# Mask of the row sums on GpSimd made one item ahead, between the block inverse and the root of the output norm

## What was changed

The mask of item 0 is made ahead of the loop. In pass t POOL no longer makes the mask of item t+3 behind `nk`; it makes that of item t+4 behind the block inverse and ahead of `rstd`. There it waits for the row sums of item t+4 and, as `gm` has one buffer, for ACT to have read the mask of item t+3 (`a_dec`).

```diff
         def _(pool):
             steps = 2 + 2 * (BLK - 2)
 
+            def mask(m, ring):
+
+                pool.wait_ge(rows_in, 16 * (m + 1))
+                wait(pool, a_dec, 4 * m)
+                nc.gpsimd.tensor_tensor(gm[:], gr[:, ring].rearrange("p (u i) -> p u i", u=U), bc(never, 1, U),
+                                        ALU.add).then_inc(g_gm, 1)
+
+            mask(0, 0)
+
             def body(t, r, cx, loop):
                 steady = not isinstance(t, int)
                 m1, mb, m3 = t + AHEAD, t + 2, t
@@ -911,10 +920,6 @@
-                pool.wait_ge(rows_in, 16 * (m1 + 1))
-                wait(pool, a_dec, 4 * m1)
-                nc.gpsimd.tensor_tensor(gm[:], gr[:, (r + 1) % 2].rearrange("p (u i) -> p u i", u=U), bc(never, 1, U),
-                                        ALU.add).then_inc(g_gm, 1)
                 if steady or mb >= 0:
@@ -949,6 +954,7 @@
                     nc.gpsimd.tensor_tensor(tl[:, 1], tl[:, 0].rearrange("p a b -> p b a"), all1, ALU.mult).then_inc(g_blk, 1)
 
+                mask(m1 + 1, r % 2)
                 if steady:
                     pool.wait_ge(d_var, m3 + 1)
                     nc.gpsimd.tensor_tensor(rstd[:], var[:], mhalf[:], ALU.pow).then_inc(g_rstd, 1)
```

## The program it belongs to

```python
mixed = silu(causal_depthwise_conv(einsum('bsh,ch->bcs', x, Wqkv), conv_w))
q, k, v = split(mixed)                      # q, k: 16 heads, v: 32 heads, of 128
beta = sigmoid(b); g = -exp(A_log) * softplus(a + dt_bias)
for t in tokens:                            # per head
    state = state * exp(g[t])
    delta = (v[t] - state.T @ l2norm(k[t])) * beta[t]
    state = state + outer(l2norm(k[t]), delta)
    core[t] = state.T @ (l2norm(q[t]) / sqrt(128))
y = core * rsqrt(mean(core * core) + 1e-6) * norm_w * silu(z)
x = layernorm(x + einsum('bsv,hv->bsh', y, Wout))
x = layernorm(x + x @ (weight * scale_weight).T + bias)
```

## Where the time went without the edit

| | |
|---|---|
| time, median of 3 runs | 2629.11 us (2628.61 to 2630.21) |
| the profiled execution's own time; its span | 2629.19 us; 2627.1 us |
| granted TensorE clock, mean | 0.994 of full speed |
| busy: PE, DVE, POOL, ACT | 97%, 84%, 64%, 59% of the span |
| chain of work that ended last | PE 89%, DMA 4%, DVE 3%, issue 2%, ACT 1% |
| DVE `os<-os,rstd` (L820), 128 times | 213.1 us, 1665 ns each |
| POOL `gm<-gr,cst` (L916), 131 times | 166.1 us, 1268 ns each |
| POOL `rstd<-var,mhalf` (L954), 128 times | 130.2 us, 1017 ns each |
| POOL idle before its block inverse, waiting for a DMA | 445.6 us over 130 times |

### Profiler output for the unedited kernel

The page is one execution under the profiler, slowest core; times in us unless marked ns, Lnnn a source line. Parts: engine busy times, 40 slices in busy tenths (PEclk is TensorE's granted clock), DMA queues, the critical chain, the costliest instruction groups (busy, mean ns, idle before and its releaser), DMA issues.

```text
span 2627.1 us, 78626 instructions
## 1 busy us (share of the span) xinstructions
PE 2535.3 (97%) x23918; PEld 2125.7 (81%) x23918; DVE 2197.2 (84%) x5343; ACT 1550.4 (59%) x5335; POOL 1692.0 (64%) x4565
## 2 busy tenths in 40 slices
PE   4799999999999999999999999999999999999996
PEld 3688888888888888888888888888888888888885
DVE  3788888888888888888888888888888888888888
ACT  2566666656666566665666666656666566665662
POOL 0666666666666666666666666666666666666664
PEclk9999999999999999999999999999999999999998
DMA  3221121211212121121212112121211212122121
GB/s 125 43 51 39 40 51 39 49 43 35 53 39 49 43 46 41 39 50 43 46 41 52 37 42 46 41 51 39 52 35 41 51 38 52 41 43 46 38 49 39
DMA packets 406620, 120.91 MB, mean 46 GB/s; under 512 B 307064, under 2 KB 384712, under 8 KB 406344
## 3 DMA queue, kind: packets, MB, share of 16 engines
q1 hardware_dynamic: 401992, 103.76, 18.3%
q10 hardware_dynamic: 4608, 16.91, 1.7%
HBM read 71.35 MB, written 44.90 MB: 44 GB/s over the span
## 4 chain that ended last, share of the span: by engine, by line
PE 89%; DMA 4%; DVE 3%; issue 2%; ACT 1%; POOL 0%; SPq 0%; ACTq 0%; POOLq 0%; DVEq 0%
PE bank L338 19%; PE bank L332 12%; PE bank L344 10%; PE bank L422 10%; PE bank L356 10%; PE bank L495 7%; PE bank L385 4%; DMA wh<-wall 4%; PE bank L458 3%; PE bank L398 3%; PE bank L414 3%; PE bank L487 2%; PE bank L449 2%; PE bank L466 2%; PE bank L386 1%
## 5 line engine op out<-in xcount | busy, mean ns | idle before, releaser
L945 POOL TENSOR_TENSOR tl<-tl,prod 32x14 f32<-32x14 f32 (+6 forms) x1820 | 533.0, 293 | 142.5
L941 POOL TENSOR_TENSOR prod<-lanes,tl 32x14 f32<-32x14 f32 (+6 forms) x1820 | 487.9, 268 | 142.6
L338 PE MATMUL bank<-xw,wh 128*128 (+1 forms) x2096 | 534.4, 397 | 20.1 <-issue 8.0
L338 PEld LDWEIGHTS bank<-xw,wh 128*128 128x128 f32 x2096 | 376.1, 189 | 92.4 <-issue 17.4
L740 DVE SCALAR_TENSOR_TENSOR cv<-bank,wh,cv 128x256 f32<-128x256 f32 x786 | 366.4, 480 | 59.1 <-ACT cv L563 49.7
L931 POOL TENSOR_TENSOR tl<-lanes,cst 32x256 f32<-32x256 f32 x130 | 109.5, 843 | 445.6 <-DMA lanes<-m_rows 445.6
L563 ACT ACTIVATE ckq<-bank,wh 128x256 f32<-128x256 f32 x262 | 124.0, 473 | 409.1 <-PE bank L338 409.1
L740 DVE SCALAR_TENSOR_TENSOR ckq<-bank,wh,ckq 128x256 f32<-128x256 f32 x786 | 353.7, 478 | 6.7 <-ACT ckq L563 2.1
L344 PE MATMUL bank<-state,kq 128*128 128x256 f32 x1024 | 286.1, 402 | 1.9 <-DVE os L820 1.8
L422 PE MATMUL bank<-xw,wh 128*128 (+1 forms) x1048 | 260.9, 390 | 0.0
L495 PE MATMUL bank<-wo,og 128*128 128x256 f32 x1032 | 245.8, 381 | 0.9 <-DVE og L826 0.9
(11 more groups left out here) (132 smaller groups left out, 5986.5 us busy)
## 6 DMA issues: line engine op xcount, KB each, us to landing
gr<-g_rows SPq DMA_DIRECT2D x132, 256.0 KB, 3.3
m_rows<-mp SPq DMA_DIRECT2D x130, 256.0 KB, 2.3
mp<-cst SPq DMA_DIRECT2D x1040, 4.0 KB, 1.8
tu<-from_lanes SPq DMA_DIRECT2D x1032, 8.0 KB, 1.8
wh<-wall ACTq DMA_DIRECT2D x16, 776.0 KB, 6.3
from_lanes<-tl SPq DMA_DIRECT2D x258, 32.0 KB
lanes<-m_rows SPq DMA_DIRECT2D x130, 32.0 KB, 1.9
wo<-wout ACTq DMA_DIRECT2D x16, 256.0 KB, 2.7
```

Source lines behind the costliest of these rows:

```text
L338: last = nc.tensor.matmul(bank(g, NB, WIN), w[:, n, k, :], xw[:, cx, k, :, :], start=k == 0, stop=k == KT - 1)
L941: nc.gpsimd.tensor_tensor(part, bc(lanes[:, j, j + 1:], 2, j), bc(tl[:, 0, j, 0:j], 1, n), ALU.mult).then_inc(g_step, 1)
L945: nc.gpsimd.tensor_tensor(tl[:, 0, j + 1:, 0:j], tl[:, 0, j + 1:, 0:j], part, ALU.subtract).then_inc(g_step, 1)
```

## Forecast, written ahead of the run

The prediction took PE's wait for DVE's product of `os` with `rstd` to set each pass of about 19.33 us. It summed 0.23 us more for each of 128 passes to 29 us, hence 2658 us, 1.1% slower, range 2598 to 2675.

## On the chip

The kernel now needs 1.3% less time.

The kernel became faster: 2593.78 us, median of 4 runs (2592.83 to 2594.83), against 2629.26 us, median of 4 runs of the kernel before. The ratio is 0.9865, 95% interval 0.9848 to 0.9882: 35.5 us less, or 0.277 us for each of the 128 passes. The profiled span is 2591.0 us, at the same granted clock of 0.994.

A forecast was written before the change was run, and what follows sets the result against it.

The forecast's parts named there:

- the mask holds the product up, and PE waits for the product: DVE's product of `os` with `rstd`: 0.68 us with POOL idle, 1.63 beside the mask; PE's weight load idle 0.31 us for it.
- being ahead none: At ACT's `dec`: the earlier mask gives nothing back, since `dec` wasn't waiting for it.
- the mask's new place delays the root: On POOL: the mask waits for `dec`, runs about 1319.05 to 1320.32, and `rstd` then runs until 1321.31.
- the product would then wait for `nkr`: Behind `rstd`: `nkr`, 0.69 us, holds the product until 1321.98; it ends at about 1322.53, 0.23 us later per pass.
- strongest other way: If `nkr` doesn't hold DVE up: product about 1321.40 to 1322.08, 0.22 us sooner per pass, about 2600 us; faster 0.23.
- The prediction's first step: At the turn of each pass: what ends the product later or sooner moves the whole pass of about 19.33 us.

## Looking back

### Why the prediction had the wrong sign

The prediction was 2658 us, 1.1% slower; the kernel took 2593.78 us, 1.35% faster, just below the range. The main cause of the gain: DVE's product of `os` with `rstd` no longer runs beside the mask on POOL, and so takes 0.69 us instead of 1.63. It ends some 0.29 us sooner in each pass, although `rstd` comes later, and PE had been waiting for it by about as much, 0.31 us in the pass shown before.

- **That the mask holds the product up, and PE waits for the product: right.** With a spare addition of the mask's size put back ahead of the product in the changed kernel, the product took 1.76 us and the kernel 2725.2 us. With the mask made one item ahead but left in its old place, the kernel took 2626.1 us, no different from before (ratio 0.9996, 0.9986 to 1.0006). So the place makes the whole gain and being ahead none, as the prediction said: ScalarE's decay matrix `dec`, which reads the mask, wasn't waiting for it.
- **That the mask's new place delays the root: right.** The mask starts 0.07 us behind the end of `dec`, the root starts at its end, and DVE waits 51.6 us in sum for the root, a wait that the kernel before hadn't.
- **That the product would then wait for `nkr`, the small power operation right behind the root: wrong, and the step that turned the sign.** The prediction held the product up until the end of `nkr`, to end 0.55 us behind it, and so 0.23 us later in each pass than before. But `nkr` ran from 1304.54 to 1305.24, the product from 1304.60 to 1305.29, in its bare 0.69 us. The prediction took it that what the mask's addition and a multiplication of the block inverse did to a DVE operation, a power operation does too. No row bore that out: in the trace of the kernel before, no DVE operation with two SBUF inputs runs beside a power operation. And it is false for them: a 128x4 power operation of 1.01 us put in that place left the product at 0.69 us and the kernel at 2594.6 us, and a 128x14 one of 2.58 us left a copy with both inputs in SBUF at 0.18 us, a copy that took 1.37 beside the mask. Without this step the sum came out at 0.22 us sooner in each pass and about 2600 us: the prediction had this as its strongest other way, and gave a faster kernel a chance of 0.23.
- **The size.** The product's end moved by 0.29 us relative to `dec`, against 0.22 in that other way; most of the difference is that the product started 0.03 us behind the root's end, where the sum had 0.09. The pass got 0.277 us shorter. In the changed kernel the product ends at 1305.29 and PE's weight loads of the projections, which come ahead of its state product, at 1305.31: so the product moved by about as much as PE had waited for it, and an earlier end would have met these loads. That the two ends nearly meet is chance; the prediction had no such limit. The wait of PE for the product that the profile shows fell from 34.9 to 1.6 us, beside a span that is 36.1 us shorter.
- **How far it goes.** The prediction's first step was that an earlier end of the product moves the whole pass. That holds only as long as PE waits for it. With the mask behind the root instead of ahead of it, the product ended 0.42 us sooner still, which by that step is worth some 54 us; the kernel took 2589.2 us, 4.6 us less than the changed one and not clear of the noise, because PE's weight loads of the projections then ran 0.44 us beyond the product's end. The change took nearly all that lay in this wait.

On this the Trainium skill, "SBUF — State Buffer", section "Who interferes with whom", says that a DVE instruction with two SBUF inputs contends with a GpSimd instruction that reads SBUF, and calls the shared port pair an exclusive lock. For the mask the traces agree: the product ended 0.55 us behind the end of the mask that ran beside it. For the power operations they don't: these read SBUF too, and neither the product nor the copy was held, so the measurement decides.

### What to carry to other kernels

A DVE operation of far more than its usual time, at an engine that shows no idle time ahead of it, is a wait that the page counts as busy: compare it with the same operation where the other engine is idle (0.68 against 1.63 us here), and look at what POOL runs beside it. Price a collision by the kind of POOL operation, from a row where that very kind runs beside such a DVE operation; if there is none, the forecast has two outcomes, and the chances should say so. And cap the gain by the wait that it can remove: PE's idle time ahead of the consumer was 34.9 us, the change gave 35.5, and with the product ending another 0.42 us sooner the time fell by no more than some 5 us.

### What was not expected of the hardware

POOL's power operations grow by some 0.16 us with each element of a partition (0.70 us for 2, 1.02 for 4, 2.58 for 14) and don't hold a DVE operation with two SBUF inputs while they compute. The other way round they can be held: where the product was running first, with the spare addition or with the mask behind the root, `nkr` took 1.15 to 1.16 us instead of 0.70, ending some 0.56 us behind the product. This fits an operation that collides with DVE only while it reads its inputs at the start, and computes on its own after that; the runs show the durations, and that reading of them is argued, not shown.
